# Expert layers: a 128x1024 product turned by VectorE in 32x32 blocks, with the bias given to ScalarE per partition

**Trace summary.** One profiled execution on the slowest core, in us unless ns is written; L12 is line 12 of the kernel. 1 busy time (PEld: TensorE's weight loads), 2 busy tenths in 40 slices (PEclk: granted clock), 3 DMA queues, 4 the chain that ended last, 5 costly groups with the idle time before them and its releaser, 6 DMA issues. The chain is left out here.

```text
span 2181.7 us, 37723 instructions
## 1 busy us (share of the span) xinstructions
PE 1591.2 (73%) x9274; PEld 1045.4 (48%) x9275; DVE 1385.0 (63%) x4509; ACT 799.4 (37%) x1710; POOL 679.4 (31%) x903
## 2 busy tenths in 40 slices
PE   5979999579999947856565666566554258999990
PEld 4855555446776624433333333333332155666760
DVE  2544444444444435899999999999999443444436
ACT  1214444111111103747575757575765221111110
POOL 1321111023223214234444444444543402323221
PEclk9999999689999965878686868786765578999995
DMA  7400000311111124000000000000020051011103
GB/s 261 149 5 11 10 10 6 117 41 33 32 34 33 30 87 154 6 1 7 1 6 1 6 1 6 1 6 1 6 116 1 0 198 49 31 34 34 31 29 116
DMA packets 57878, 92.69 MB, mean 42 GB/s; under 512 B 5968, under 2 KB 47760, under 8 KB 57232
## 3 DMA queue, kind: packets, MB, share of 16 engines
q1 hardware_dynamic: 40944, 61.70, 8.1%
q0 software_dynamic: 7488, 20.46, 3.0%
q10 hardware_dynamic: 9312, 9.18, 1.4%
HBM read 74.81 MB, written 16.52 MB: 42 GB/s over the span
## 5 line engine op out<-in xcount | busy, mean ns | idle before, releaser
L1453 PE MATMUL c_t<-ident,c_prob 128*128 128x128 f32 x512 | 113.0, 360 | 305.8 <-POOL c_prob L1252 305.7
L1940 DVE MATCH_REPLACE8 w_up<-c_top,w_up 128x256 f32<-128x256 f32 x768 | 308.2, 408 | 1.6 <-issue 1.5
L1252 POOL TENSOR_TENSOR c_prob<-w_up,c_prob 128x512 f32<-128x512 f32 x128 | 162.6, 1270 | 447.6 <-ACT c_prob L1809 447.6
L2441 ACT ACTIVATE e_hid<-e_raw 128x512 f32<-128x512 f32 x156 | 98.3, 630 | 529.7 <-DVE e_raw L2471 529.7
L1936 DVE MAX8 c_top<-w_up 128x8 f32<-128x256 f32 x768 | 286.5, 413 | 3.3 <-DVE c_top L1936 3.2
L2391 PE MATMUL e_u<-w_up,e_xgT 128*128 x624 | 285.6, 601 | 1.9 <-DVE e_xgT L2451 1.4
L2412 PE MATMUL e_yb<-w_down,e_hidT 128*128 x1248 | 282.5, 379 | 1.1 <-DVE e_hidT L2459 1.1
L2412 PEld LDWEIGHTS e_yb<-w_down,e_hidT 128*128 128x128 f32 x1248 | 231.2, 190 | 30.7 <-issue 2.5
L1453 PEld LDWEIGHTS c_t<-ident,c_prob 128*128 128x128 f32 x512 | 72.9, 179 | 349.1 <-POOL c_prob L1252 291.5
L2471 DVE TENSOR_TENSOR e_raw<-e_u,r_bias_up 128x512 f32<-128x512 f32 x156 | 107.9, 692 | 147.3 <-PE e_u L2391 147.3
L1809 ACT ACTIVATE c_prob<-w_up,c_neg_max 128x256 f32<-128x256 f32 x256 | 115.8, 500 | 193.0 <-DVE w_up L1940 192.9
(11 more groups left out here) (315 smaller groups left out, 2841.1 us busy)
## 6 DMA issues: line engine op xcount, KB each, us to landing
w_up<-in_L_up SPq DMA_DIRECT2D x16, 1024.0 KB, 14.1
w_down<-in_L_down SPq DMA_DIRECT2D x16, 1024.0 KB, 12.0
r_bias_up<-in_L_b_up SPq DMA_DIRECT2D x2, 4096.0 KB, 18.6
c_cT<-in_ctxT SPq DMA_DIRECT2D x16, 256.0 KB, 2.7
x_rows<-x_all SPq DMA_DIRECT2D x2, 2048.0 KB, 8.9
w_down<-ys SPq DMA_DIRECT2D x16, 256.0 KB, 3.0
k_rows<-ys ACTq DMA_DIRECT2D x16, 256.0 KB, 2.8
x_all<-in_x ACTq DMA_DIRECT2D x1, 2048.0 KB, 13.0
```

The costliest lines, as they stand in the source:

```text
L1252: nc.gpsimd.tensor_tensor(prob[:, u % 2, :, :], kept[:, u % 2, :, :], prob[:, u % 2, :, :], ALU.subtract).then_inc(c_p_ready, 1)
L1453: last = nc.tensor.transpose(t_bank[:, c:c + P], prob[:, u % 2, h, kt * P:(kt + 1) * P], g.ident[:, :])
L1940: last = nc.vector.match_replace(rest[:, u % 2, h, :], top8[:, u % 2, h, r, :], src[h], NEG)
L2441: nc.scalar.activation(hid[:, c * 512:(c + 1) * 512], raw[:, c * 512:(c + 1) * 512], func)\
```

**Starting point.**

| | before |
|---|---|
| time, median of 3 | 2184.67 us |
| profiled execution: time, span | 2183.49 us, 2181.7 us |
| TensorE busy over the span | 1591.2 us (73%) |
| VectorE busy | 1385.0 us (63%) |
| ScalarE busy | 799.4 us (37%) |
| GpSimd busy | 679.4 us (31%) |
| first up product, layer 0 / layer 1 | 454.07 us / 1807.57 us |
| last down product of layer 1 starts | 2119.42 us |

**Task.**

```python
# layer 0 (layer 1 is the same with silu and its own weights)
logits = einsum('bsd,ed->bse', x, w_router)
top_vals, top_idx = top_k(logits, 2)
up   = einsum('eud,bsd->bseu', w_up, x) + b_up          # 256 -> 1024 units
h    = gelu(up)
down = einsum('edu,bseu->bsed', w_down, h) + b_down     # 1024 -> 256
y    = sum over the 2 chosen experts of softmax(top_vals) * down
```

**Patch.** The up product of a tile now lies in one 128x1024 tensor of two banks, of which there are two (one per tile parity), and the loop body is that of a pair of tiles. VectorE reads it in 16 instructions, each 32 tokens x (8 groups of 32 units), transposes each 32x32 block and writes it to the partitions of its units, so that `raw` holds units on partitions and tokens along the row. ScalarE then adds the bias as one value per partition in the activation, in eight 128x128 instructions for the eight groups of 128 units, and its output is directly the stationary operand of `down`. The TensorE transposes, their banks, and the VectorE bias add and copy are gone. ScalarE now also copies out the turned rows. The up bias is loaded as 64 rows of 128 and transposed once. TensorE's order becomes `up(j+2)`, `take(j+3)`, `down(j)`.

```diff
-                sp.dma_start(r.bias_up[:, :], w.b_up.broadcast_to([P, E * U])).then_inc(r.bias_loaded, 16)
+                sp.dma_start(r.bias_up[:, :], w.b_up.rearrange("o (m p) -> (o m) p", p=P)).then_inc(r.bias_loaded, 16)
...
-        raw = core.sb(f"{tag}_raw", [P, U])
-        hid = core.sb(f"{tag}_hid", [P, U])
-        hidT = core.sb(f"{tag}_hidT", [P, UC, P])
+        bias_upT = core.sb(f"{tag}_bias_upT", [P, E * UC])
+        raw = [core.sb(f"{tag}_raw{n}", [P, UC, P]) for n in range(2)]
+        hid = core.sb(f"{tag}_hid", [P, UC, P])
-        up_bank = [core.ps(f"{tag}_u{n}") for n in range(2)]
-        t_bank = [core.ps(f"{tag}_t{n}") for n in range(2)]
+        up_bank = [core.ps(f"{tag}_u{n}", (P, U)) for n in range(2)]
...
-                def up(j):
+                def up(j, s):
                     e = pe.value_load(r.expert[0:1, bass.ds(j, 1)], min_val=0, max_val=E - 1)
                     pe.wait_ge(xgT_ready, j + 1)
-                    wait_reuse(pe, raw_ready, j * CH)
+                    wait_reuse(pe, raw_ready, j - 1)
...
-                def turn(j):
-                    for c in range(CH):
-                        pe.wait_ge(hid_ready, j * CH + c + 1)
...
                 def down(j):
...
+                    pe.wait_ge(hid_ready, j + 1)
...
-                def tile(j):
-                    turn(j)
-                    up(j + 1)
-                    take(j + 2)
+                def tile(j, s):
+                    up(j + 2, s)
+                    take(j + 3)
                     down(j)
...
+                def activate(j, s):
+                    e = act.value_load(r.expert[0:1, bass.ds(j, 1)], min_val=0, max_val=E - 1)
+                    act.wait_ge(raw_ready, j + 1)
+                    wait_reuse(act, down_ps, j)
+                    for n in range(UC):
+                        last = nc.scalar.activation(hid[:, n, :], raw[s][:, n, :], func,
+                                                    bias=bias_upT[:, bass.ds(e * UC + n, 1)])
+                    last.then_inc(hid_ready, 1)
...
+                def tile(j, s):
+                    activate(j, s)
+                    take(j + 3)
...
+                def turned(j, s, first, end):
+                    for n in range(first, end):
+                        tokens, units = n // QUADS, n % QUADS
+                        src = fold(up_bank[s][tokens * QUAD:(tokens + 1) * QUAD, :], UC)
+                        last = nc.vector.transpose(
+                            raw[s][units * QUAD:(units + 1) * QUAD, :, tokens * QUAD:(tokens + 1) * QUAD],
+                            src[:, :, units * QUAD:(units + 1) * QUAD])
+                    if end == QUADS * QUADS:
+                        last.then_inc(raw_ready, 1)
...
+                def ready(j):
+                    dve.wait_ge(up_ps, j + 1)
+                    wait_reuse(dve, hid_ready, j - 1)
...
+                def tile(j, s):
+                    ready(j + 2)
+                    turned(j + 2, s, 0, 8)
                     result(j)
+                    turned(j + 2, s, 8, QUADS * QUADS)
```

More of the change, by code:

```diff
@@ L2297, in _, with each_pair_of_tiles @@
                 nc.vector.tensor_tensor(r.tokens[:, :], copy[:, 0, :], copy[:, 1, :], ALU.add)
[L2300 to L2304, removed]
+def each_pair_of_tiles(engine, body, n):
+    body(0, 0)
+    body(1, 1)
+    with engine.Fori(2, n, 2) as j:
+        body(j, 0)
+        body(j + 1, 1)
 def expert_phase(nc, g, tag, r, b_down, x_rows, ys, func):
@@ L2318, in expert_phase @@
         bias_down_loaded = core.sem(f"{tag}_bias_down_loaded")
-        raw = core.sb(f"{tag}_raw", [P, U])
-        hid = core.sb(f"{tag}_hid", [P, U])
-        hidT = core.sb(f"{tag}_hidT", [P, UC, P])
+        bias_upT = core.sb(f"{tag}_bias_upT", [P, E * UC])
+        raw = [core.sb(f"{tag}_raw{n}", [P, UC, P]) for n in range(2)]
+        hid = core.sb(f"{tag}_hid", [P, UC, P])
         y = core.sb(f"{tag}_y", [P, D])
-        up_bank = [core.ps(f"{tag}_u{n}") for n in range(2)]
-        t_bank = [core.ps(f"{tag}_t{n}") for n in range(2)]
+        up_bank = [core.ps(f"{tag}_u{n}", (P, U)) for n in range(2)]
         x_bank = core.ps(f"{tag}_x")
         y_bank = core.ps(f"{tag}_yb")
[L2327 to L2331, removed]
+        bias_bank = core.ps(f"{tag}_bb")
+        carrier, index_ready, bias_ps, bias_ready = (core.sem(f"{tag}_{n}") for n in (
+            "carrier", "index_ready", "bias_ps", "bias_ready"))
+        xg_loaded, xgT_ps, xgT_ready, up_ps, raw_ready, hid_ready, down_ps, y_ready, y_stored = (
+            core.sem(f"{tag}_{n}") for n in ("xg_loaded", "xgT_ps", "xgT_ready", "up_ps", "raw_ready", "hid_ready",
+                                             "down_ps", "y_ready", "y_stored"))
         CH = U // 512
-        last_tile = ROUTED - 1
+        QUAD = 32
+        QUADS = P // QUAD
+        WHOLE = ROUTED - 3
         with nc.Block() as block:
@@ L2357, in scatter @@
                         .then_inc(y_stored, 16)
-                for j in range(3):
+                for j in range(4):
                     gather(j)
-                gather(3)
+                gather(4)
                 scatter(0)
-                with pool.Fori(1, ROUTED - 3) as j:
-                    gather(j + 3)
+                with pool.Fori(1, ROUTED - 4) as j:
+                    gather(j + 4)
                     scatter(j)
-                for j in range(ROUTED - 3, ROUTED):
+                for j in range(ROUTED - 4, ROUTED):
                     scatter(j)
@@ L2390, in up @@
                             at = e * (KC * U) + (k * U + c * 512)
-                            last = nc.tensor.matmul(up_bank[c][:, :], xgT[:, k, :],
+                            last = nc.tensor.matmul(up_bank[s][:, c * 512:(c + 1) * 512], xgT[:, k, :],
                                                     g.w_up[:, bass.ds(at, 512)], start=k == 0, stop=k == KC - 1)
-                        last.then_inc(up_ps, 1)
-                def turn(j):
-                    for c in range(CH):
-                        pe.wait_ge(hid_ready, j * CH + c + 1)
[L2398 to L2403, removed]
+                    last.then_inc(up_ps, 1)
                 def down(j):
@@ L2414, in down @@
+                    for n in range(UC):
+                        at = e * (UC * D) + n * D
+                        last = nc.tensor.matmul(y_bank[:, 0:D], hid[:, n, :], g.w_down[:, bass.ds(at, D)],
+                                                start=n == 0, stop=n == UC - 1)
                     last.then_inc(down_ps, 1)
+                pe.wait_ge(r.bias_loaded, 16)
+                nc.tensor.transpose(bias_bank[:, 0:E * UC], r.bias_up[:, :], g.ident[0:E * UC, 0:E * UC])\
+                    .then_inc(bias_ps, 1)
@@ L2416, in _ @@
                 pe.wait_ge(g.experts_loaded, (r.layer + 1) * 2 * E * 16)
                 take(0)
-                up(0)
+                up(0, 0)
                 take(1)
-                def tile(j):
-                    turn(j)
-                    up(j + 1)
-                    take(j + 2)
-                    down(j)
[L2427 to L2431, removed]
@@ L2432, in _ @@
-                down(last_tile)
+                up(1, 1)
+                take(2)
+                def tile(j, s):
+                    up(j + 2, s)
+                    take(j + 3)
+                    down(j)
+                each_pair_of_tiles(pe, tile, WHOLE)
+                up(WHOLE + 2, 0)
+                down(WHOLE)
+                down(WHOLE + 1)
+                down(WHOLE + 2)
             @block.scalar
             def _(act):
[L2436 to L2442, removed]
@@ L2444, in _, with take @@
-                each_tile(act, activate, ROUTED)
+                def take(j):
+                    act.wait_ge(xgT_ps, j + 1)
+                    wait_reuse(act, up_ps, j)
+                    nc.scalar.activation(xgT[:, :, :], fold(x_bank[:, 0:KC * P], KC), ACT.Copy)\
+                        .then_inc(xgT_ready, 1)
+                def activate(j, s):
+                    e = act.value_load(r.expert[0:1, bass.ds(j, 1)], min_val=0, max_val=E - 1)
+                    act.wait_ge(raw_ready, j + 1)
+                    wait_reuse(act, down_ps, j)
+                    for n in range(UC):
+                        last = nc.scalar.activation(hid[:, n, :], raw[s][:, n, :], func,
+                                                    bias=bias_upT[:, bass.ds(e * UC + n, 1)])
+                    last.then_inc(hid_ready, 1)
@@ new lines, in _ @@
+                act.wait_ge(bias_ps, 1)
+                nc.scalar.activation(bias_upT[:, :], bias_bank[:, 0:E * UC], ACT.Copy).then_inc(bias_ready, 1)
+                for j in range(3):
+                    take(j)
+                act.wait_ge(bias_ready, 1)
+                def tile(j, s):
+                    activate(j, s)
+                    take(j + 3)
+                each_pair_of_tiles(act, tile, WHOLE)
+                for n in range(3):
```

(23 more changed lines are left out.)

**Effect.** Slower: a run takes 0.53% more time than it did.

The changed kernel takes 2197.52 us (median of 5, 2189.39 to 2198.94) against 2184.67 us: a ratio of 1.0053, 95% interval 1.004 to 1.0065. It is slower by half a per cent.

The account below looks back on a forecast made before the run. TensorE was taken to set the pace: 2184.7 - 69 (its transposes removed) + 6 (stage starts and ends) = 2122 us, put at 2125 for some waits in the loop; range 2111 to 2165 us.

Parts of the forecast that it names:

- TensorE sets the pace, and taking its transposes away leaves 7.11 us: Expert-stage loop: TensorE, busy throughout, bounds each tile; removing its 0.88 us transpose step gives 7.11 us, 69 us in all.
- A transpose costs what a copy of 256 elements a partition costs, pitch 0.34 us: VectorE per tile: 16 transposes at about 0.34 us take 5.4 us, about 6 us with result and waits, under 7.11.
- Slower if a transpose costs 0.55 us, because of fill and drain or of 32 partitions: Rival: VectorE's transposes out of a bank set 9.25 us per tile, 2283 us in all; chance of slower 0.17.
- ScalarE needs about 2.5 us for eight activations and hides behind TensorE: Per tile: eight activations, plus a 0.4 us copy, fit within the 3.65 us of up and take.
- Start and end cost about 3 us a stage: Each expert stage: the first and last tiles' 16 transposes and 8 activations run in series, adding 6 us in all.
- The smaller bias load was hidden anyway: Up bias load: already hidden before the change, so making it smaller was given no gain in the sum.

**Why the change came out 0.5% slower, and the prediction did not hold.**

The main cause: the 16 VectorE transposes of a tile, each over 32 partitions, come 0.46 us apart and not 0.34 as forecast, so VectorE and not TensorE sets the pace. Each of them reads or writes another group of 32 partitions than the one before it, and then it starts only 13 ns after its predecessor has ended, where transposes on unchanged groups start some 68 ns before that end, 0.33 to 0.39 us apart. 16 x 0.46 + 0.46 for the result is 7.82 us, and the trace shows 7.83 us per tile with VectorE busy 97% of the time. TensorE could have gone on at 7.11 us; the loop's gain was 7.98 - 7.83 = 0.15 us a tile, 11 us in all. Against it the starts and ends of the two expert stages lost 14.1 and 12.4 us, so that the stages together came out 15.3 us longer.

The causal test: where the four transposes in a row kept the group of 32 partitions they read and the (other) group they wrote, 16 transposes of the same size took 5.88 us, the tile 7.11 us and the kernel 2129.2 us (one run). With the loops exchanged, so that the written group stayed for four instructions and only the read one changed, it took 2196.3 us, as the change itself. Plain copies with the change's operands came 0.436 us apart and gave 2155.5 us (one run), so transposing costs only about 0.025 us more than copying; most of the 0.12 us surplus over the forecast's 0.34 is there without it. That is also what the Trainium skill states in "VectorE: DVE Perf Modes", section "Two Vector instructions with no wait between them": an instruction whose start quadrant (the group of 32 partitions at which it starts) for the input differs from the last one read, or for the output from the last one written, starts only when every earlier VectorE instruction has finished. The traces agree in all three cases: both groups kept (68 ns before the end), only the read one changed and only the written one changed (13 ns after it).

Point by point:

- "TensorE sets the pace, and taking its transposes away leaves 7.11 us": right for TensorE. With four transposes of 128 partitions in place of the sixteen (which leave each block in its group of partitions, so that other hidden values come out), VectorE fell to 26% and the tile took 7.11 us, the kernel 2128.6 us, next to the 2125 predicted.
- "A transpose costs what a copy of 256 elements a partition costs, pitch 0.34 us": the step that failed. The 0.34 is the 0.415 us of one copy less the overlap of two copies in a row on the same 128 partitions (1.29 us for two where one, in the row below, takes 0.69), and these transposes don't get that overlap. The duration was near (446 ns for the copy's 415); the distance was 0.46. The prediction itself worked out that 0.42 us would make VectorE equal to TensorE, but took the overlap for granted.

```profile
462.70 0.69 DVE L2459 COPY e_hidT<-e_t 128x512 f32<-128x512 f32 x1 [0.48 <-PE e_t L2401]
```

- "Slower if a transpose costs 0.55 us, because of fill and drain or of 32 partitions": the right engine, another mechanism and another size. It is nothing that the transpose has and a copy has not, as copies with the same operands cost nearly the same, and 32 partitions are not it, as 32-partition transposes on one group came 0.33 to 0.39 us apart.
- "ScalarE needs about 2.5 us for eight activations and hides behind TensorE": right, 2.44 us.
- "Start and end cost about 3 us a stage": mis-sized. They cost 14.1 and 12.4 us (the two stages grew by 8.5 and 6.8 us although the loop gained 5.6 us in each). At the start, the first tile's transposes take 7.4 us before anything can use them, and the up product of tile 2 waits 3.0 us for its bank. TensorE's new order also puts three up products (3.7 us for one at the full clock) ahead of the first down product where there were two. In layer 1 the third of them, behind that 3.0 us wait, took 5.39 us, with a granted clock of 0.50 from 1830 to 1833 us. With four short transposes in place of the sixteen the wait was gone, and the first down product still came 3.2 and 4.3 us later than before. The third up product is of that size, but no run took it away, so this part is argued and not shown. At the end, the result of tile 36 stands behind the 16 transposes of tile 38, so TensorE waits 7.83 us for its bank. The next down product then takes 6.22 us for 3.72, with a granted clock of 0.50 from 762 to 771 us. Putting that result ahead of the transposes alone brought the kernel to 2184.6 us, a ratio to before of 1.0007 (0.9993 to 1.002). The Trainium skill, "TensorE: Matmul & The Clock Gate", section "Part 1: The HAM clock gate", says that activity is what releases the throttle and that it comes back when TensorE idles. The trace agrees: the clock was 1.00 from 500 to 754 us and fell to 0.50 in that wait.
- "The smaller bias load was hidden anyway": nothing speaks against it. The routing's first product came at 444.15 us after and 442.31 before, and no wait on that load shows in the stages.

Of the 72 us between 2125 and 2197.5, the slower pace is 2 x 35 x (7.83 - 7.11) = 50 us, and the starts and ends are most of the rest.

What stays open: in which form the held start is decided in the chip (only the times show it), and how much of the later start of each stage is TensorE's new order. The time between the stages, where no code changed, differs by up to 9 us from run to run (1025 us in the trace before, 1016 to 1024 in the others), which is why single runs here are compared by their stages.

**What to carry to other kernels.**

Before many small VectorE instructions replace TensorE work, count them at their full distance: here that was the duration plus 13 ns wherever consecutive ones read or wrote another group of 32 partitions, and not the overlapped distance of a row of like instructions. Work out both engines' sums per tile, as a gain on the one counts only down to the other's sum (here 7.98 to 7.83, not to 7.11). Where a loop's order is unrolled for the last tiles, keep in it the small instruction that frees a bank ahead of the long one that nobody waits for yet.

**What the runs showed of the hardware.**

- VectorE transposes of 32x256 on unchanged groups of 32 partitions start 63 to 72 ns before the end of the one before; with another group on either side they start 13 ns after it, and take some 40 ns longer. Together that is 0.12 us per instruction: 16 of them took 7.36 us where each changed a group, and 5.88 us where one in four did. The same holds whether the read group alone or the written group alone changes.
- A 32x256 f32 transpose out of a bank takes 395 to 456 ns and is barely dearer than a copy of that shape (436 to 456 ns against 412 to 431, both with a group changed each time). A transpose of 128x256 takes 405 to 451 ns, so 32 partitions cost as much as 128, and reading one group of 32 partitions and writing another is free in itself (5.88 us for the 16 transposes of a tile, as with writes to the group that is read).
- A down product of 16 instructions takes 3.71 us at the full clock and took 6.22 us after TensorE had idled 7.83 us, with the granted clock at 0.50 for most of it. Behind a shorter wait of 2.88 us it took 5.10 us in one layer's end and 3.72 us in the other's.
